# Folding a depthwise convolution into the weights of the FFN before it

### Which function is being tuned?

```python
def layer0(x, cond, w0, w1, conv_w, conv_b, w2):
    ys = cond / sqrt(128)                                    # 2 x 128
    d = rsqrt((ys * ys) @ (w0 * w0) + 1e-8)
    z = ((x * ys[:, None, :]) @ w0) * d[:, None, :]          # modulation
    h = bit_linear(z, w1)                                    # 128 -> 512
    h = depthwise_conv1d(h, conv_w, conv_b)                  # 3 taps along the tokens, zero-padded, per hidden channel
    h = silu(h)
    return bit_linear(h, w2)                                 # 512 -> 128

def bit_linear(x, w):
    sx = 127 / max(abs(x)) over the features of each token   # x -> round(x * sx) / sx
    sw = 1 / mean(abs(w))                                    # w -> clip(round(w * sw), -1, 1) / sw
    return quantised(x) @ quantised(w).T

x = x + layer0(x, cond_1024, ...)
# layer 1: shift each token towards the one before it (xk, xr), put xk into the slots of 16 experts
# (expert by a hash of the token id, 64 slots each), relu squared FFN per expert, take the rows back,
# gate by sigmoid(xr @ w_recept.T); then RMS norm and a soft mixture over 512 slots with a GELU FFN
x = x + layer1(x, token_ids, cond_1024, ...)
```

### What does the change do?

The three taps are multiplied into the ternary w1 on TensorE (w1 times a diagonal of each tap), and each of the three products is split into a high and a low fp32r part. A token tile's hidden layer is then one sum in token rows: the tile's quantised tokens, shifted by one, by none and by minus one, as high x high, low x high and high x low, nine matmuls of 512 columns, and a tenth for the bias. Zero columns at both ends of each batch are the padding. SiLU reads that sum, and the turn into token rows is gone. The modulation and its normaliser are multiplied into w0 (once per batch), the rounding of both weights becomes two comparisons, tiles 2 to 7 of the tokens are rounded by ScalarE and four of them rescaled by GpSimd, and the diagonal of the slots moves from GpSimd to ScalarE. The banks, the pipeline's order and the places of the dispatches are laid out anew; GpSimd's second set of one-hot matrices waits for the last convolution, whose weights lie where three of them go.

```diff
-        dvec = sb("dvec", [P, B, D])
+        wmod = sb("wmod", [P, B, D])
...
-        xqh = sb("xqh", [P, B, S], fp32r)
-        xql = sb("xql", [P, B, S], fp32r)
+        xqh_pad = sb("xqh", [P, B, S + 2], fp32r)
+        xql_pad = sb("xql", [P, B, S + 2], fp32r)
+        xqh, xql = xqh_pad[:, :, 1:S + 1], xql_pad[:, :, 1:S + 1]
...
-        conv4 = [conv[:, 0, :], conv[:, 1, :], xTs[:, 0, :], xTs[:, 1, :]]
...
+        tapdiag = g[:, 1, 0:3, :]
+        gtile = g[:, 0, 0:2, :]
+        wcv = permT[:, 0:3, :].rearrange("p r (h n) -> p (r h) n", h=2)
+        wch, wcl = wcv[:, 0:3, :], wcv[:, 3:6, :]
+        BR = 33
...
+        STEPS = T + 6
+        DISPATCH_AT = (8, 8, 9, 10, 11, 12, 13, 13)
...
-        ROUNDED_BY_ACT = (2, 3)
+        ROUNDED_BY_ACT = (2, 3, 4, 5, 6, 7)
+        RESCALED_BY_POOL = (2, 3, 6, 7)
+        def x1_bank(b):
+            return ps[:, 512 * 2 + 256:512 * 3 + 256] if b == 0 else bank(4)
...
-            sp.dma_start(cw[:, :, :], l0_conv_w.rearrange("(c p) o k -> p c (o k)", p=P)).then_inc(conv_in, 16)
-            sp.dma_start(vrows[0:HC, :], l0_conv_b.rearrange("(c p) -> c p", p=P)).then_inc(vec_in, 16)
+            sp.wait_ge(bias_zero, 1)
+            for row in (0, BR - 1):
+                sp.dma_start(bias_rows[row:row + 1, :], l0_conv_b.rearrange("(o h) -> o h", o=1)).then_inc(bias_in, 16)
...
+            pool.memset(bias_rows[:, :], 0.0).then_inc(bias_zero, 1)
...
+            pool.wait_ge(conv_in, 16)
+            for k in range(3):
+                pool.tensor_tensor(tapdiag[:, k, :].rearrange("p (c n) -> p c n", c=HC),
+                                   ident[:, :].unsqueeze(1).to_broadcast([P, HC, P]),
+                                   cw[:, :, k:k + 1].to_broadcast([P, HC, P]), ALU.mult).then_inc(tapdiag_ready, 1)
+            edges = ones[:, 0:2 * B].rearrange("p (b e) -> p b e", b=B)
+            pool.tensor_scalar(xqh_pad[:, :, 0:S + 2:S + 1], edges, 0.0, None, ALU.mult).then_inc(edge0_ready, 1)
+            pool.tensor_scalar(xql_pad[:, :, 0:S + 2:S + 1], edges, 0.0, None, ALU.mult).then_inc(edge0_ready, 1)
             pool.tensor_copy(onesr[:, :], ones[:, :]).then_inc(onesr_ready, 1)
+            for t in RESCALED_BY_POOL:
+                pool.wait_ge(xstat, 4 * (t // TB) + 4)
+                pool.wait_ge(xround_act, ROUNDED_BY_ACT.index(t) + 1)
+                pool.tensor_scalar(xqf[:, t, :], xqf[:, t, :], MAGIC, stat[:, 3, t:t + 1],
+                                   ALU.subtract, ALU.mult).then_inc(xround_pool, 1)
             pool.wait_ge(slot_ready, 1)
             pool.wait_ge(const_ready, NCONST)
-            pool.tensor_tensor(diag[:, :, :], ident[:, :].unsqueeze(1).to_broadcast([P, T, P]),
-                               route[:, 3, :].unsqueeze(2).to_broadcast([P, T, P]), ALU.mult).then_inc(diag_ready, 1)
             for t in range(T):
                 pool.tensor_scalar(one_hot(t), iota_s[:, :], route[:, 3, t:t + 1], None, ALU.is_equal)\
@@ -491,6 +484,7 @@
             pool.tensor_tensor(rowsum[:, 2, 0:JS], stat[:, 10, 0:JS], neghalf[:, 0:JS], ALU.pow).then_inc(serms, 1)
             pool.wait_ge(slotrow_ready, NH)
+            pool.wait_ge(h_ready, T)
...
+            act.dma_start(cw[:, :, :], l0_conv_w.rearrange("(c p) o k -> p c (o k)", p=P)).then_inc(conv_in, 16)
...
+            for b in range(B):
+                act.wait_ge(xT0_ready, b + 1)
+                act.activation(xTs[:, b, :], bank(b), ACT.Copy).then_inc(xTs_ready, 1)
...
+            def take_taps(k):
+                act.wait_ge(tapW_ready, k + 1)
+                act.activation(wch[:, k, :], bank(k), ACT.Copy).then_inc(wch_ready, 1)
...
+            def slot_diag(t):
+                act.wait_ge(slot_ready, 1)
+                act.activation(diag[:, t, :], ident[:, :], ACT.Copy, scale=route[:, 3, t:t + 1]).then_inc(diag_col, 1)
...
-            def centre_tap(k):
-                c = k % HC
-                act.wait_ge(h_ready, k + 1)
-                if k == 0:
-                    act.wait_ge(vcols_ready, 1)
-                    act.wait_ge(cwb_ready, 1)
-                if k >= 4:
-                    act.wait_ge(g_ready, k - 3)
-                act.activation(conv4[k % 4], h_bank(k), ACT.Identity, bias=cb[:, c:c + 1],
-                               scale=cwb[:, c, 1:2]).then_inc(centre_ready, 1)
-            def silu(k):
-                act.wait_ge(taps_done, 2 * (k + 1))
-                act.activation(g[:, k // HC, k % HC, :], conv4[k % 4], ACT.Silu).then_inc(g_ready, 1)
+            def silu(t):
+                act.wait_ge(h_ready, t + 1)
+                if t >= 2:
+                    act.wait_ge(hround_ready, t - 1)
+                act.activation(gtile[:, t % 2, :], conv_bank(t), ACT.Silu).then_inc(g_ready, 1)
...
+            round_x_act(0)
+            act.wait_ge(bias_in, 32)
+            act.activation(brow[:, :], bias_rows[:, :], ACT.Copy).then_inc(bias_ops, 1)
+            take_taps(0)
+            take_taps(1)
+            take_xq_hi(0)
+            take_taps(2)
+            act.wait_ge(w2_in, 16)
+            act.activation(w2t[:, :], w2_sb[:, :], ACT.Abs, accum_out=beta[:, 1:2]).then_inc(w2abs_ready, 1)
+            round_x_act(1)
             for s in range(STEPS):
-                k = HC + 1 + s
-                if k + 1 < NCH:
-                    centre_tap(k + 1)
-                if group_ending(s - 3) is not None:
-                    take_xT(group_ending(s - 3))
+                if s < T:
+                    silu(s)
+                if s == 0:
+                    take_xq_hi(1)
+                if 0 <= s - 2 < T:
+                    take_hidden(s - 2)
+                if s < T:
+                    round_hidden(s)
...
+            dve.wait_ge(drow_ready, 1)
+            for b in range(B):
+                dve.scalar_tensor_tensor(wmod[:, b, :], w0[:, :], ys[:, 0, b:b + 1], bank(5)[:, D * b:D * b + D],
+                                         ALU.mult, ALU.mult).then_inc(wmod_ready, 1)
...
+            def ternary(n, w, t, ops):
+                dve.wait_ge(beta_ready, 3 * n + 3)
+                dve.tensor_scalar(t, w, beta[:, 6:7], None, ALU.is_lt).then_inc(ops, 1)
+                dve.wait_ge(ops, 1)
+                dve.scalar_tensor_tensor(t, w, beta[:, 7:8], t, ALU.is_gt, ALU.subtract).then_inc(ops, 1)
...
+            def take_taps_lo(k):
+                dve.wait_ge(wch_ready, k + 1)
+                dve.tensor_tensor(wcl[:, k, :], bank(k), wch[:, k, :], ALU.subtract).then_inc(wcl_ready, 1)
+            weight_scale(0)
+            ternary_w1()
+            largest(0)
+            scale_of(0)
+            round_x(0)
+            rescale(0)
...
-            def demodulate(b):
-                c = slice(TB * b, TB * b + TB)
-                dve.wait_ge(modl_ready, b + 1)
-                dve.wait_ge(dvec_ready, 1)
-                dve.tensor_tensor(x1[:, c, :], bank(3 + b).rearrange("p (t d) -> p t d", t=TB),
-                                  dvec[:, b, :].unsqueeze(1).to_broadcast([P, TB, D]), ALU.mult)\
-                    .then_inc(x1_ready, 1)
...
+            take_taps_lo(0)
+            take_taps_lo(1)
+            take_xq_lo(0)
+            take_taps_lo(2)
+            dve.wait_ge(bias_ops, 1)
+            dve.tensor_tensor(brow[BR - 1:BR, :], bias_rows[BR - 1:BR, :], brow[BR - 1:BR, :], ALU.subtract)\
+                .then_inc(bias_ops, 1)
+            largest(1)
+            scale_of(1)
+            rescale(1)
             dve.wait_ge(vecT_ready, 1)
...
-            def outer_tap(k, first):
-                c, h, cv = k % HC, h_bank(k), conv4[k % 4]
-                if first:
-                    dve.wait_ge(centre_ready, k + 1)
-                    dve.scalar_tensor_tensor(cv[:, 1:S], h[:, 0:S - 1], cwb[:, c, 0:1], cv[:, 1:S],
-                                             ALU.mult, ALU.add).then_inc(taps_done, 1)
-                else:
-                    dve.wait_ge(taps_done, 2 * k + 1)
-                    dve.scalar_tensor_tensor(cv[:, 0:S - 1], h[:, 1:S], cwb[:, c, 2:3], cv[:, 0:S - 1],
-                                             ALU.mult, ALU.add).then_inc(taps_done, 1)
...
+            def tap_weights(k):
+                pe.wait_ge(tapdiag_ready, k + 1)
+                for c in range(HC):
+                    last = mm(bank(k)[:, P * c:P * c + P], w1t[:, c, :], tapdiag[:, k, P * c:P * c + P],
+                              start=True, stop=True)
+                last.then_inc(tapW_ready, 1)
...
+            pe.wait_ge(w1_ops, 2)
+            tap_weights(0)
+            tap_weights(1)
+            turn_xq(0)
+            tap_weights(2)
...
-            def hidden(k):
-                b, c = k // HC, k % HC
-                if k == 0:
-                    pe.wait_ge(wq1_ready, 1)
+            def conv_tile(t):
+                b, o = t // TB, P * (t % TB)
+                if t == 0:
+                    pe.wait_ge(edge0_ready, 2)
+                    pe.wait_ge(onesr_ready, 1)
                     pe.wait_ge(vcols_ready, 1)
```

(185 more changed lines are left out.)

273 lines of the change are left out of this document (78 added, 195 removed).

### What does the profiler show before the change?

The page is one execution under the profiler, slowest core; times in us unless marked ns, Lnnn a source line. Parts: engine busy times, 40 slices in busy tenths (PEclk is TensorE's granted clock), DMA queues, the critical chain, the costliest instruction groups (busy, mean ns, idle before and its releaser), DMA issues.

```text
span 131.8 us, 2026 instructions
## 1 busy us (share of the span) xinstructions
PE 109.5 (83%) x704; PEld 88.8 (67%) x704; DVE 88.5 (67%) x227; ACT 69.1 (52%) x131; POOL 55.3 (42%) x40
## 2 busy tenths in 40 slices
PE   0893752499554989999997999999999999999991
PEld 0792531277333768779986876878766767899991
DVE  2388999998999978759964225999975764000331
ACT  3334463899875775243296011679956839801100
POOL 7020099999999999899910012040000000000000
PEclk9999777556999999999999999999999999999999
DMA  3939999400000000000000000000000000000022
GB/s 102 270 90 351 345 289 296 135 0 0 0 5 0 2 0 0 0 5 0 0 5 0 0 0 0 2 0 0 5 0 0 0 0 0 5 0 0 5 79 80
DMA packets 7981, 6.82 MB, mean 52 GB/s; under 512 B 786, under 2 KB 6692, under 8 KB 7972
## 3 DMA queue, kind: packets, MB, share of 16 engines
q1 hardware_dynamic: 7808, 6.63, 17.0%
q10 hardware_dynamic: 164, 0.07, 0.2%
HBM read 6.18 MB, written 0.52 MB: 51 GB/s over the span
## 4 chain that ended last, share of the span: by engine, by line
PE 60%; DVE 25%; ACT 8%; issue 3%; DMA 2%; ACTq 0%; DVEq 0%
PE ps L1368 5%; PE ps L1410 5%; PE ps L1397 5%; PE ps L1377 5%; PE ps L1219 3%; PE ps L1327 3%; PE ps L1349 3%; PE ps L1222 3%; PE ps L1328 3%; DVE xqf L787 2%; DVE stat L883 2%; DMA x_sb<-in_x_dram 2%; DVE xql L972 2%; PE ps L1082 2%; PE ps L1353 2%
## 5 line engine op out<-in xcount | busy, mean ns | idle before, releaser
L497 POOL TENSOR_SCALAR permT<-slotrow,slot_id 128x1024 fp32r<-128x1024 f32 x8 | 23.2, 2921 | 0.6 <-PE ps L1222 0.6
L1068 DVE SCALAR_TENSOR_TENSOR dispT<-ps,rowsum,xn 128x128 f32<-128x128 f32 x8 | 2.8, 351 | 15.8 <-PE ps L1410 15.8
L1051 DVE TENSOR_REDUCE rowsum<-ps 128x1 f32<-128x512 f32 x16 | 11.0, 688 | 3.2 <-PE ps L1356 2.2
L678 ACT ACTIVATE hsq<-ps,rowsum 128x512 f32<-128x512 f32 x16 | 11.1, 695 | 1.6 <-DVE rowsum L1051 1.4
L487 POOL TENSOR_SCALAR perm<-iota_s,route 128x1024 fp32r<-128x1024 f32 x4 | 11.6, 2907 | 0.0
L487 POOL TENSOR_SCALAR permT<-iota_s,route 128x1024 fp32r<-128x1024 f32 x4 | 11.3, 2834 | 0.0
L1368 PEld LDWEIGHTS ps<-ident,hsq 128*128 128x128 f32 x64 | 7.9, 141 | 3.8 <-issue 1.9
L503 POOL TENSOR_TENSOR stat<-stat,neghalf 128x2 f32<-128x2 f32 x4 | 2.8, 704 | 18.0 <-DVE stat L1006 18.0
L1183 PE MATMUL ps<-ident,hr 128*128 128x128 f32 x32 | 5.1, 283 | 5.6 <-ACT hr L584 5.5
L1368 PE MATMUL ps<-ident,hsq 128*128 128x128 f32 x64 | 9.6, 272 | 0.2 <-issue 0.2
L1183 PEld LDWEIGHTS ps<-ident,hr 128*128 128x128 f32 x32 | 3.4, 140 | 7.4 <-ACT hr L584 7.2
(11 more groups left out here) (214 smaller groups left out, 292.7 us busy)
## 6 DMA issues: line engine op xcount, KB each, us to landing
wkey<-in_L_cond_w_key_dram SPq DMA_DIRECT2D x1, 2048.0 KB, 8.7
x_sb<-in_x_dram SPq DMA_DIRECT2D x2, 256.0 KB, 3.3
w_sb<-in_L_ffn_w_dram SPq DMA_DIRECT2D x2, 256.0 KB, 4.0
v<-in_L_ffn_w_dram SPq DMA_DIRECT2D x2, 256.0 KB, 9.7
out_dram<-dispT SPq DMA_DIRECT2D x4, 128.0 KB, 2.2
se<-n_L_ffn_slot_embeds_dram SPq DMA_DIRECT2D x1, 256.0 KB, 2.9
w<-in_L_cond_weight_dram ACTq DMA_DIRECT2D x1, 64.0 KB, 2.7
wr<-in_L_cond_w_recept_dram SPq DMA_DIRECT2D x1, 64.0 KB, 2.6
```

The lines of the kernel that those rows point to most:

```text
L497: pool.tensor_scalar(permT[:, j, :], slotrow[:, :], slot_id[:, j:j + 1], None, ALU.is_equal)\
L678: act.activation(prob[:, u % PR, :], bank(u % 4), ACT.Exp, bias=rowsum[:, 0, u:u + 1], accum_out=rowsum[:, 1, u:u + 1]).then_inc(exp_ready, 1)
L1051: dve.tensor_reduce(rowsum[:, 0, u:u + 1], bank(u % 4), X, ALU.max, negate=True)\
```

### How fast was the old version?

| | before |
|---|---|
| median time | 135.09 us (134.19 to 136.02, 3 runs) |
| span of the profiled execution | 131.8 us |
| time of the profiled execution as run | not recorded beside its span |
| TensorE busy | 109.5 us (83%) |
| VectorE busy | 88.5 us (67%) |
| ScalarE busy | 69.1 us (52%) |
| GpSimd busy | 55.3 us (42%) |
| mean granted TensorE clock | 0.948 |

### What was expected?

The limit moves from VectorE and ScalarE to TensorE, whose work from 17.5 us ends the last dispatch at 56.4 us plus short stalls, against 57.6 us: just under 1 us gained, 134.2 us, range 130.5 to 138.0.

### Did it help?

Run time went up by 9.9%.

The changed kernel takes 148.69 us (147.35 to 149.99), the kernel before 134.64 us in the same comparison: a ratio of 1.099, 95% interval 1.090 to 1.108. That is 14 us slower, outside the predicted range.

A forecast was written before the change was run, and what follows sets the result against it.

The forecast's parts named there:

- the sum itself: TensorE from 17.5 us: 19.2 convolution, 2.5 slow clock, 9.5 transposes and others, 7.7 dispatches; last dispatch ends at 56.4 us.
- plus a few short stalls: TensorE's waits up to the end of the last dispatch, added to 56.4 us without a size of their own.
- the sum's terms without the slow clock: TensorE: 19.2 us convolution, about 9.5 us transposes, second FFN matmuls and slot rows, 7.7 us for eight dispatches.
- The limit moves to TensorE: Token tiles: VectorE and ScalarE are relieved, TensorE gets ten matmuls per tile where it had two, 2.4 us at best.
- A start at 17.5 us: First convolution tile: preparing tap weights and low parts puts it at about 17.5 us; first FFN started at 14.93 us.
- 2.4 us for a tile at the full clock, 2.5 us extra for a slow start: TensorE's convolution: eight tiles at 2.4 us make 19.2 us, plus about 2.5 us for a slow clock at first.
- The last dispatch follows the last tile by TensorE's work alone: End of the tiles: TensorE's work, including eight dispatches of four matmuls at 7.7 us, sets the last dispatch at 56.4 us.
- GpSimd caps the gain near 69 us: GpSimd's one-hot rows end near 69 us, so the combine matmuls, at 71.81 us, come forward 2.5 us at most.
- The way to the slow side: Low clock through four convolution tiles, 7.6 us rather than 2.5, gives about 139 us; slower by over 2%: chance 0.24.

### Why was the prediction wrong?

It forecast 134.2 us, no difference to speak of; the kernel took 148.69 us against 134.64 us.

**The main cause is the order of work on the in-order engines; the added matmuls are the smaller part.** With all nine passes of the convolution kept, and only the order of the streams changed ("the queues in order" below), the kernel took 139.22 us, and its ratio to the kernel before fell from 1.099 to 1.040. Moved were the first tile's wait for columns that it does not read (now at the second tile), the second batch's tokens and w2 behind the tiles that don't need them, two dispatches ahead of a wait, and on ScalarE the copy of w2 ahead of the slots' diagonals and the copies for the token shift ahead of the rounding of the newest tile. Against that, leaving out six of the nine passes, 48 of the 72 matmuls, with the order as changed, took the ratio only to 1.062 (143.55 us). Both together gave 1.019 (136.46 us).

**The step that failed** was the sum itself: TensorE's work added up from a start at 17.5 us "plus a few short stalls", 56.4 us for the end of the last dispatch. It ended at 71.3 us, 14.9 us later. Of these, 5.8 us are the start of the first tile (23.31 us), and 9.1 us are the way from there to the last dispatch, 48.0 us where the sum had 38.9. The stalls, put at next to nothing, and the low clock behind them were most of the second part: with the order changed and the same matmuls this way took 41.8 us. The rest, 2.9 us, is for the most part TensorE's own work, sized too small: in that order it ran at the full clock (1.00) and was busy 39.3 us between 20 and 62.5 us, where the sum's terms without the slow clock make 36.4. Point by point:

- *The limit moves to TensorE.* True only from the fifth tile on, where a tile took 3.5 us and TensorE had no pause. Between 20 and 55 us TensorE was busy 29.6 of 35 us, at a mean granted clock of 0.90. With the queues in order the same 142 matmuls took 28 us, at 1.00. In the kernel before VectorE was full over such a stretch (7.86 of 8 us), in the changed one it was not (3.63); that it had hidden such waits before is our reading, and no run shows it.
- *A start at 17.5 us.* It was 23.31 us, 5.8 us late. Three of these were the wait for the columns: without it the first tile started at 20.32 us, and the kernel took 144.94 us. The rest is preparation that was sized too small: three tap products, their copies and low parts took from 15.15 to 19.95 us, where the kernel before turned w1 and copied it in 1.4 us. Multiplying the normaliser on afterwards, instead of folding it into the weight, let the first two tap products start 2.6 us earlier, but the third one stood behind transposes that waited for GpSimd, the low parts were ready at 20.76 us, and the kernel took 147.77 us, no gain.
- *2.4 us for a tile at the full clock, 2.5 us extra for a slow start.* Both right for the tiles: 2.5 us a tile in the middle, and 4.9 us for the first one, at a granted clock of 0.50.
- *The last dispatch follows the last tile by TensorE's work alone.* From the last tile's maximum on VectorE to the end of the last dispatch it took 16.4 us, where the kernel before took 11.2. TensorE's stream had the transposes of a later pair, which waited for ScalarE's rounding of the newest tile, ahead of two dispatches that were ready. With these two a step earlier this stretch was 13.7 us and the kernel took 146.16 us.
- *GpSimd caps the gain near 69 us.* Its one-hot rows ended at 79.8 us, with the combine matmuls at 85.35 us; there was no gain to cap.
- *The way to the slow side.* The price of 139 us was laid on a low clock in the first four tiles. The low clock did come, in the first tile and in the first dispatches, but behind idle time: TensorE had stood idle for 3.0 us before the one, and for 1.3 and 1.6 us shortly before the others. With the wait for the columns gone the first tile ran at the full clock.

The parts don't add up, and that is part of the finding. The wait for the columns taken away, and the two dispatches put a step earlier, gave ratios of 1.073 and 1.080 each by itself, and 1.072 both together: a wait removed uncovered the next one in a stream, and the end moved further only when several more were removed at once. Six passes fewer brought the ratio from 1.099 to 1.062 in the order as changed, gained 1.1 us, within the noise, with two waits gone, and 2.8 us with the queues in order; the last is the price of the passes where TensorE is the limit.

What is left with the queues in order lies, by the trace, in the start: the first tile starts at 20.63 instead of 14.93 us, 5.7 us later, and from there to the last dispatch the kernel takes 41.8 us, 0.8 us less than the kernel before. No run moved that start by itself in that order. Nor were the moves within the streams tried one by one.

### What carries over to other kernels?

A sum of the busiest engine's work is a lower bound; before it is taken for the time, each engine's program order is to be read for things that stand ahead of the new loop and wait for someone else. When a change moves work from a full engine to one that had time to spare, the order that suited the old loop is to be gone through again. Waits in one stream cover each other: removing a second one showed nothing here (1.073 with one gone, 1.072 with two), where removing several more together took the ratio to 1.040.

### What did the runs show of the hardware?

Fewer matmuls lowered the clock. With the first tile's wait for the columns gone and two dispatches a step earlier, the kernel was run with all nine passes of a tile and with three. With three it was granted 0.50 from 30 to 40 us, where with nine it was granted 0.93; of the two levels, 1.2 and 2.4 GHz, it had the lower one throughout that stretch. Over the whole kernel the mean was 0.915 to 0.951 in four runs with three passes, and 0.974 to 0.998 in four with nine. With three passes a tile's three matmuls and bias took 2.3 us (32.91 to 35.25, and before it 29.86 to 32.20), nearly the 2.5 us of all ten at the full clock.

VectorE was slowed beside GpSimd. The two scalings of the identity for the normaliser took 0.48 us in the kernel before; beside GpSimd's new products of the tap diagonals they took 1.99 us. The timeline of the changed kernel:

```profile
7.46 3.06 POOL L461 TENSOR_TENSOR g<-ident,cw 128x512 f32<-128x512 f32 x3
7.61 1.99 DVE L715 TENSOR_SCALAR ddiag<-ident,dcol 128x128 f32<-128x128 f32 x2 [0.31 <-POOL dcol L458]
```

The Trainium skill, in "SBUF — State Buffer", section "Who interferes with whom", says that the two engines share a pair of ports, taken for a whole instruction, and that VectorE's tensor_scalar can need it. The trace agrees: the two scalings took 0.99 and 1.08 us, about as long as one of GpSimd's products each (1.05 us), and the second ends at 9.60 us, behind GpSimd's second product. The prediction gave GpSimd's new work no price on VectorE; what it cost the whole kernel was not tried.
